# Second attention and second expert stage in one block, with the first 16 expert tiles dealt between the last batches' chains

## What was changed

The two blocks of the second layer become one. Once the first 12 batches are counted, a first table deals out 16 tiles that are already full; a second table deals out the other 23 from the final counts, starting where the first one stopped. The steps for the last batch, and the two routing steps behind it, are written out by hand on each engine, with the steps of the first tiles dealt between their pieces. The expert stage's buffers take the place of buffers that only the front of the attention uses, and its banks are attention banks. The result row of a tile is computed in step s - 3 instead of s - 2, ahead of the low half of tile s - 1, with four offset buffers instead of two. The table's computation is cut into 14 numbered links, with three additions in place of eight for the running sum; the first layer's table uses it too.

```diff
+EARLY1, HEAD1, FULL_FROM = 16, 15, B - 5
...
-            phase_attn1(nc, a, g)
-            end_of_phase(nc, g)
-            phase_experts1(nc, a, g, out)
+            phase_layer1(nc, a, g, out)
...
+        elif i == 3:
+            ch.mark(tt(scan[:, 1:E1], before[:, 1:E1], before[:, 0:E], ALU.add))
+        elif i == 4:
+            ch.mark(tt(before[:, 2:E1], scan[:, 2:E1], scan[:, 0:E - 1], ALU.add))
+        elif i == 5:
+            ch.mark(tt(before[:, 5:E1], before[:, 5:E1], before[:, 1:5], ALU.add))
+        elif i == 6:
+            ch.mark(v.scalar_tensor_tensor(base, before, -float(P), base, ALU.mult, ALU.add))
+            if self.full:
+                ch.mark(v.tensor_scalar(self.taken, before, float(tiles), float(P), ALU.min, ALU.mult))
+        elif i == 7:
+            ch.mark(v.tensor_copy(steps[:, 0:1], base[:, 0:1]))
+            ch.mark(tt(steps[:, 1:E1], base[:, 1:E1], base[:, 0:E], ALU.subtract))
+            if self.full:
+                ch.mark(tt(self.next_start, self.taken[:, 1:E1], self.taken[:, 0:E], ALU.subtract))
+        elif i == 8:
+            ch.mark(tt(after, tf[:, 0:routed].unsqueeze(2).to_broadcast(full), before.unsqueeze(1).to_broadcast(full), ALU.is_ge))
+            if self.full:
+                ch.mark(tt(self.next_start, self.next_start, self.start, ALU.add))
...
+    def vector_table(self, v, beside=lambda i: None):
+
+        for i in range(self.LINKS):
+            self.vector_link(v, i)
+            beside(i)
...
-                    tile(9 + i)
+                    if i in (4, 9):
+                        tile(9 + i // 9)
...
-def over_tiles(eng, step, n, experts=None, next_weights=None, at=-3):
+def over_tiles(eng, step, n, experts=None, next_weights=None, at=-3, loop=8):
...
-        loops = [(8, 8 + (n - 3 - 8) // 4 * 4, False)]
+        loops = [(loop, loop + (n - 3 - loop) // 4 * 4, False)]
...
     def pool_step(self, pool, s, q):
-        i, p = s - 1, (q - 1) % 2
+        i, y = s - 1, (q - 1) % self.NY
         if within(i, self.tiles):
             pool.wait_ge(self.b2_scaled, i + 1)
-            pool.tensor_tensor(self.yb[p][:], self.yb[p][:], self.tokens[(q - 1) % self.NZ][:, 0:C], ALU.add).then_inc(self.offset_ready, 1)
-
-        i, p = s - 2, (q - 2) % self.NY
+            pool.tensor_tensor(self.yb[y][:], self.yb[y][:], self.tokens[y][:, 0:C], ALU.add).then_inc(self.offset_ready, 1)
+
+        i, p = s - 3, (q - 3) % self.NY
         if within(i, self.tiles):
...
+        i, y = s - 3, (q - 3) % self.NY
+        if within(i, self.tiles) and layer == 1:
+            token = self.tokens[y]
+            v.wait_ge(self.stored[y], count((i - y) * (16 // self.NY)))
+            v.wait_ge(self.offset_ready, i + 1)
+            v.tensor_copy(self.number[y][:], token[:, NUMBER - TOKEN:NUMBER - TOKEN + 1])
+            v.wait_ge(self.y_done, i + 1)
+            v.scalar_tensor_tensor(self.ys[y][:], self.Y[(q + 1) % 2], token[:, SCALE - TOKEN:SCALE - TOKEN + 1], self.yb[y][:], ALU.mult, ALU.add).then_inc(self.y_out, 1)
...
-        i, p = s - 2, q % 2
-        if within(i, self.tiles) and layer == 1:
-            y = (q - 2) % self.NY
-            token = self.tokens[y]
-            v.wait_ge(self.stored[y], count((i - y) * (16 // self.NY)))
-            v.wait_ge(self.offset_ready, i + 1)
-            v.tensor_copy(self.number[y][:], token[:, NUMBER - TOKEN:NUMBER - TOKEN + 1])
-            v.wait_ge(self.y_done, i + 1)
-            v.scalar_tensor_tensor(self.ys[y][:], self.Y[p], token[:, SCALE - TOKEN:SCALE - TOKEN + 1], self.yb[p][:], ALU.mult, ALU.add).then_inc(self.y_out, 1)
...
-def phase_experts1(nc, a, g, out):
-
-    with ExitStack() as c:
-        pb = lambda n: c.enter_context(nc.psum_tensor(f"e1_{n}", [P, 512], F32))
-        ex = Experts(nc, g, on_left(nc, c), 1, out, [[pb(f"first{p}")] for p in range(2)], [pb(f"hidden_cols{p}") for p in range(2)],
-                     [pb(f"y{p}")[:, 0:C] for p in range(2)], None)
-        with nc.Block() as block:
-            @block.sync
...
+        full_table = Table(nc, g, 1, [sb("full_table_space", [P, 1024])[:]], "t1_full", tiles=EARLY1, full=True)
+        table = Table(nc, g, 1, [sb("table_space", [P, 1280])[:]], "t1", tiles=ROUTED1 - EARLY1, at=EARLY1, rest_of=full_table)
+        dummies_padded = sem("dummies_padded")
...
+        ex = Experts(nc, g, on_left(nc, c), 1, out, [[WB], [BC]], [BT, PJ], [SC[:, 0:C], O[:, 0:C]], None)
+        last = B - 1
...
+        def full_rows_written(eng):
+
+            for p in range(2):
+                eng.wait_ge(rt.scattered[p], len(range(p, FULL_FROM + 1, 2)) * T * 16)
...
-                over_batches(sp, -4, step, B - 5)
-                table.pad(sp, range(0, E, 2))
+                over_batches(sp, -4, step, B - 5, stop=B)
+
+                def tile_step(s, q, filling):
+                    ex.sp_step(sp, s, q)
+                sp.wait_ge(s1_turned, B)
+                full_rows_written(sp)
+                sp.wait_ge(full_table.ready, 1)
+                for s in range(-3, 8):
+                    tile_step(s, s % 4, False)
+                table.pad(sp, range(E))
+                for s in range(8, EARLY1 - 3):
+                    tile_step(s, s % 4, False)
                 table.finish(sp)
                 rt.finish(sp, False)
-                sp.wait_ge(biases_in, 32)
                 sp.wait_ge(dummies_padded, 16 * E)
+                sp.wait_ge(table.ready, 1)
+                over_tiles(sp, tile_step, ROUTED1, None, None, EARLY1 - 3, EARLY1)
+                ex.sp_finish(sp)
 
...
+                    if isinstance(n, int) and n == FULL_FROM + 1:
+                        full_table.pool_iotas(pool)
                         table.pool_iotas(pool)
...
-                over_batches(pool, -4, step, B - 5)
+                over_batches(pool, -4, step, B - 5, stop=last)
+
+                def tile_step(s, q, filling):
+                    ex.pool_step(pool, s, q)
+
+                def tile(s):
+                    tile_step(s, s % 4, False)
+                rt.pool_rstd(pool, last - 1)
+                rt.pool_rstd(pool, last)
+                rt.pool_scatter(pool, last - 2, 1)
+                rt.pool_z_low(pool, last - 1, 0)
+                tile(1)
+                tile(2)
+                rt.pool_scatter(pool, last - 1, 0)
+                rt.pool_z_low(pool, last, 1)
+                tile(3)
+                tile(4)
+                tile(5)
+                rt.pool_scatter(pool, last, 1)
+                over_tiles(pool, tile_step, ROUTED1, None, None, 6, EARLY1)
 
...
-                over_batches(act, -1, step)
-                table.pad(act, range(1, E, 2))
+                over_batches(act, -1, step, stop=last)
+                experts = ex.experts_on(act)
+                tile_step = lambda s, q, filling: ex.act_step(act, experts, s, q, filling)
+                run = tile_runner(tile_step, experts)
+
+                def tile(s):
+                    run(s, s % 4, False)
+                z_bank = PT[:].rearrange("p (k s) -> p k s", k=KC)
+                exps(last)
+                prob_columns(last)
+                rt.act_exp(act, last - 2)
+                full_rows_written(act)
+                act.wait_ge(full_table.ready, 1)
+                tile(0)
+                tile(1)
+                rt.act_cols(act, last - 1, z_bank)
+                rt.act_z_high(act, last - 1, 0, False)
+                rt.act_tokens(act, last - 1, 0)
+                tile(2)
+                tile(3)
+                rt.act_exp(act, last - 1)
+                rt.act_cols(act, last, z_bank)
+                rt.act_z_high(act, last, 1, False)
+                rt.act_tokens(act, last, 1)
+                tile(4)
+                tile(5)
+                tile(6)
+                rt.act_exp(act, last)
+                for s in range(7, HEAD1):
+                    tile(s)
+                act.wait_ge(table.ready, 1)
+                over_tiles(act, tile_step, ROUTED1, experts, None, HEAD1, EARLY1)
...
+                    if within(n - 2, B):
+                        rt.vector_slots(v, n - 2, q, prefix, table_beside_slots if isinstance(n, int) and n == FULL_FROM + 3 else None)
+                    if isinstance(n, int) and n == FULL_FROM + 2:
+                        full_table.vector_numbers(v)
+                    if isinstance(n, int) and n == FULL_FROM + 3:
+                        for i in range(12, Table.LINKS):
+                            full_table.vector_link(v, i)
                         table.vector_numbers(v)
...
-                over_batches(v, -4, step, B - 5)
-                table.vector_table(v)
+                over_batches(v, -4, step, B - 5, stop=last)
+                experts = ex.experts_on(v)
+                run = tile_runner(lambda s, q, filling: ex.vector_step(v, experts, s, q, filling), experts)
+
+                def tile(s):
+                    run(s, s % 4, False)
+
+                def beside_early(i):
+                    if i == 3:
```

(184 more changed lines are left out.)

21 lines of the change are left out of this document (1 added, 20 removed).

## The computation

```python
x = x + jnp.tanh(g_xattn[0]) * _L0_xattn_ref(ctx_768, _layernorm(x), mask_BxS2_bk0, ...)
x = x + jnp.tanh(g_ffn[0]) * _L0_ffn_ref(_layernorm(x), ...)          # 8 experts, 2 per token, and one shared
x = x + jnp.tanh(g_xattn[1]) * _L1_xattn_ref(_layernorm(x), ctx_768, ctx_768, ...)
x = x + jnp.tanh(g_ffn[1]) * _L1_ffn_ref(_layernorm(x), ...)

def _L1_ffn_ref(hidden_states, w_red, wg, W1, b1, W2, b2):            # 8 experts, 1 per token
    x_red = x @ w_red
    logits = x_red @ wg_n.T                                           # wg_n: rows of wg at norm 1
    gates = jax.nn.softmax(logits, axis=1)
    scores = jnp.max(gates, axis=1)
    idx = jnp.argmax(gates, axis=1)
    h = gelu(x @ W1[idx] + b1[idx])                                   # 256 -> 512
    o = h @ W2[idx] + b2[idx]                                         # 512 -> 256
    return o * scores[:, None]
```

## The kernel as it stood

| | us |
|---|---|
| median of 3 runs | 1178.34 (1176.99 to 1180.85) |
| the profiled execution, its own time | 1176.32 |
| its span in the trace | 1174.5 |
| PE busy | 1021.7 (87%) |
| PEld busy | 806.7 (69%) |
| DVE busy | 725.8 (62%) |
| ACT busy | 593.2 (51%) |
| POOL busy | 475.6 (40%) |

### Its profile

How to read it: one execution, slowest core, us unless ns; L and a number is a source line. 1 busy time by engine, 2 the same in 40 slices (tenths; PEclk the granted TensorE clock), 3 DMA queues, 4 the chain that set the end, 5 groups by cost and what they waited for, 6 DMA issues and landing times. The chain is left out here.

```text
span 1174.5 us, 29574 instructions
## 1 busy us (share of the span) xinstructions
PE 1021.7 (87%) x7991; PEld 806.7 (69%) x7992; DVE 725.8 (62%) x2331; ACT 593.2 (51%) x1354; POOL 475.6 (40%) x588
## 2 busy tenths in 40 slices
PE   2899999999999977999999999956887888359997
PEld 1687777777777765777777777745676667336774
DVE  4667777878777764634444443324788887625554
ACT  3566666666767644444454544422444445124553
POOL 2445656656666542100000000015577675415554
PEclk9899999999999998999999999986999999679999
DMA  4113221112221113454444443333644331255452
GB/s 140 34 39 106 78 80 60 63 59 78 77 78 57 45 66 84 132 120 129 125 129 125 128 127 86 81 99 99 235 139 132 112 122 54 95 117 121 123 129 57
DMA packets 153539, 116.28 MB, mean 99 GB/s; under 512 B 87695, under 2 KB 141249, under 8 KB 153218
## 3 DMA queue, kind: packets, MB, share of 16 engines
q1 hardware_dynamic: 112658, 57.98, 18.5%
q10 hardware_dynamic: 30240, 28.11, 8.0%
q0 software_dynamic: 10576, 29.41, 7.5%
HBM read 51.82 MB, written 45.92 MB: 83 GB/s over the span
## 5 line engine op out<-in xcount | busy, mean ns | idle before, releaser
L1308 PE MATMUL a_out<-a_v_ones,a_probs 128*128 128x65 f32 x1024 | 138.8, 279 | 0.0
L1308 PEld LDWEIGHTS a_out<-a_v_ones,a_probs 128*128 128x128 f32 x1024 | 125.1, 193 | 14.7 <-issue 14.7
L524 POOL DMA_INDIRECT z_rows<-r_z_halves,r_slot_idx x96 | 95.5, 995 | 73.5 <-issue 31.4
L1845 POOL IOTA a_first_numbers<- 128x2 int32 x1 | 0.1, 129 | 299.5 <-POOLq L71 299.5
L876 ACT ACTIVATE a_probs<-a_scores,a_latent_bias,a_k_scales 128x256 f32<-128x256 f32 x128 | 65.2, 560 | 94.9 <-PE a_scores L1294 71.9
L1613 PE MATMUL a_front<-w_high,e_z_cols 128*128 (+1 forms) x416 | 89.0, 316 | 8.1 <-DMA e_z_cols<-z_rows 7.0
L1613 PE MATMUL a_scores<-w_high,e_z_cols 128*128 (+1 forms) x408 | 85.9, 312 | 1.3 <-DMA e_z_cols<-z_rows 1.3
L1633 PE MATMUL a_out<-w_high,e_hidden_high 128*128 (+3 forms) x309 | 84.5, 274 | 2.6 <-DVE e_hidden_low L1703 1.8
L1633 PE MATMUL a_out<-w_high,e_hidden_low 128*128 (+3 forms) x309 | 84.2, 272 | 0.0
L1633 PE MATMUL a_out<-w_low,e_hidden_high 128*128 (+3 forms) x309 | 84.1, 272 | 0.0
L1753 POOL DMA_INDIRECT a_y_chosen<-y_rows,a_slots x64 | 64.1, 1002 | 37.8 <-issue 22.9
(11 more groups left out here) (352 smaller groups left out, 3121.7 us busy)
## 6 DMA issues: line engine op xcount, KB each, us to landing
y_rows<-e_y_rows ACTq DMA_DIRECT2D x103, 128.0 KB
w_stage<-in_v ACTq DMA_DIRECT2D x64, 128.0 KB, 2.4
w_stage_first<-in_w SPq DMA_DIRECT2D x18, 352.0 KB
a_ctx_in<-in_ctx SPq DMA_DIRECT2D x32, 192.0 KB, 3.1
e_token_rows<-z_rows ACTq DMA_DIRECT2D x39, 129.0 KB
residual<-in_x SPq DMA_DIRECT2D x16, 256.0 KB, 3.0
z_rows<-r_z_halves SPq DMA_DIRECT2D x16, 256.0 KB, 2.2
a_y_shared<-y_rows SPq DMA_DIRECT2D x16, 256.0 KB, 2.8
```

What stands on the lines that cost most here:

```text
L524: pool.indirect_dma_start(self.rows, bass.IndirectOffsetOnAxis(ap=self.idx[p][:, k, t:t + 1], axis=0), self.zrow[p][:, t, :], None).then_i ...
L1308: ins = pe.matmul(O[t][:, h * (D + 1):(h + 1) * (D + 1)], pm[x][:, jt, t * P:(t + 1) * P], va[p][:, jt, h, :], start=i + x == 0, stop=i + ...
```

## Forecast, written ahead of the run

Nothing was taken to be at its peak where the change acts; the gain was the earlier start alone: 38 us less 7 for attention products is 31, less 7 for imperfect overlap is 24, so 1154 us, between 1143 and 1165.

## On the chip

New time over old: 0.9902, so faster.

The changed kernel takes 1168.30 us (median of 4 runs, 1166.48 to 1169.21) against 1178.57 us (median of 4 runs of the kernel before): a ratio of 0.9902, 95% interval 0.9879 to 0.9925. It is faster by about 10 us, where 24 were forecast, and lies above the forecast range of 1143 to 1165.

What follows compares the result with a forecast made beforehand.

Steps and rivals of the forecast that it cites:

- The earlier start: Ahead of the expert stage: tile 0 can start at about 1002, when the last batch's scores are done, 38 us earlier.
- The work that TensorE keeps: On TensorE: no expert product goes away; attention products left after 1000, about 7 us at full clock, now share it with tiles.
- the result row a step later: In the expert stage: result rows a step later change nothing where TensorE is already full.
- The loss by imperfect overlap: In the early part: TensorE and VectorE wait for each other; 7 us given to that and ScalarE's exp and gelu changes.
- two equally full engines: In the early part: TensorE has 56 us of work, VectorE 56 us too, from 27.5 of chains and 29 for 16 tiles.
- The slower kernel that the forecast named: Seven dealt attention pieces each stall TensorE 5 us or more, clock near half: about 1184 us; slower given 0.03.

## Review

### Why the forecast of 1154 us was too low

Stretches are counted here from the start of the last batch's score products (997.31 us in the kernel before, 999.20 in the changed one) to the end of the execution: 177.2 us before, 167.8 after. The last slots are the last batch's slot indices, the end of its routing chain.

**The earlier start: right.** Tile 0 was forecast for about 1002 us, 38 us ahead of before. It began at 1003.97, 36.5 us ahead.

**The work that TensorE keeps: right.** No product went away, about 7 us of attention products share the stretch, and the full stage runs at the same 3.04 us a tile before and after. That the result row a step later would change nothing there fits this pace; no run moved it by itself.

**The loss by imperfect overlap, put at 7 us: this step failed.** From tile 0's first product to tile 11's the kernel before took 35.48 us and the changed kernel 60.87, 25.4 more. The forecast had 14 more, 7 for the attention products and 7 for the overlap, so the loss was about 18 us in place of 7. Another 3.6 us passed behind tile 11's first product, 2.0 of them up to tile 12's (5.06 us where it was 3.07, at a granted clock of 0.58 behind the wait for its load); the forecast had nothing there. With both, it would have been 1169. The reason given with the 7 us, two equally full engines, was wrong as well: the 27.5 us counted for VectorE's chains was elapsed time, of which VectorE was busy for 18.75. In the 60.87 us VectorE was busy for 36.10 and TensorE for 44.51. Neither was full; both waited in their fixed orders. The slower kernel that the forecast named, with stalls of 5 us or more at each dealt attention piece, didn't come: TensorE's longest wait at such a piece was 3.12 us.

**Main cause: the early tiles hardly ran beside the chains, and the padding held up tile 11.** With all chains put ahead of all tiles in the same single block, the kernel took 170.6 us from the last batch's scores to the end, against 167.8 dealt and 177.2 before the change. So of the 9.4 us won in that stretch, 6.6 come with the boundary's removal, and dealing tiles between the chains adds 2.8, a difference that the times (ratios of 0.9926 and 0.9902) don't show clear of noise. The last slots stood 45.4 us behind the scores when dealt, 26.6 undealt; the seven tile steps ahead of them in VectorE's order are worth 21.3 us at full pace, and the sum, 47.9, is nearly reached. The same wait of TensorE for tile 11's load behind the padding, about 5 us, stood in both.

Two losses were shown in the traces by taking them away:

- ScalarE made a tile's high half behind the next tile's gelu, so VectorE waited 10.2 us in ten tile steps for it, 8.5 of them ahead of the final counts, with the chain's next link behind it in its order. In the full stage of the kernel before VectorE waited 1.31 us a tile there, and TensorE was full all the same (the row below). With the two swapped on ScalarE alone, the kernel took 160.7 instead of 167.8 us from the last scores, 1164.79 us in all, a ratio of 0.9833 against 0.9902. The last slots came only 2.8 us earlier and the padding 4.5, much less than the waits taken away. About 2 of the 7 us came in the full stage, so not all of this is the early tiles'.
- SyncE wrote the eight paddings, 8.55 us, once the final counts were out, ahead of tile 11's load, and TensorE waited 5.05 us. With the writes two loads later alone, the stretch took 162.3 us and the kernel 1164.34 us, ratio 0.9863. This wait was not in the forecast at all: it put the padding at nothing once the block's end was gone, though the writes had only moved into SyncE's queue of loads, all eight of them. In the kernel before SyncE and ScalarE wrote four each, in 4.56 and 4.77 us side by side.

```profile
1088.69 0.69 DVE L1703 TENSOR_TENSOR e_hidden_low<-e_hidden_cols,e_hidden_high 128x512 f16<-128x512 f32 x1 [1.31 <-ACT e_hidden_high L1675]
```

With both taken away the trace shows 154.1 us, 13.7 below the changed kernel, where the two alone gave 7.1 and 5.5; 177.2 - 24 = 153.2 was forecast. The median was 1157.97 us, 10 us below the changed kernel's. The times alone don't show the two losses adding up: that kernel's ratio, 0.9833 (0.9807 to 0.9860), is the ratio with the high half first alone, and its profiled execution was the fastest of four.

**What did not cause it.** The steps of tiles 3 and 5 inside the links that choose an expert on VectorE: with both moved behind the choices the stretch took the same 167.8 us, and waits at one place came back at another.

**What stays open.** What dealing is worth when no load waits behind the padding: with the writes moved ahead of tile 4's load in the undealt kernel, TensorE waited 3.39 us there instead. How much the clock took: the granted clock averaged 0.84 from 1003.97 to 1064.84, and tile 4's six first products took 2.56 us at the low level (0.50 granted, 1.2 GHz), where tile 12's took 1.29 at the high one. The low stretches came behind TensorE's waits, and no run changed the clock by itself. An estimate from the trace: TensorE was busy for 44.51 us in that stretch and for 33.09 between the same tiles before; about 7 of the 11.4 us more are attention products, so about 4 are slower products, and the other 14 of the 25.4 us are idle time. How much ScalarE's changes between exp and gelu took: the trace has five table loads of 1.28 us from 1011 to 1047, one in the same stretch before. One of them starts when tile 7's bias is done (1045.85), and the gelu behind it is the one for which TensorE waited 2.58 us. With all chains ahead of the tiles there was one load only, but that run changed everything else in the order too; with the two losses taken away together all five were still there.

```profile
1024.02 1.28 ACT L434 ACT_TABLE_LOAD   x1
...
1031.41 1.28 ACT L1702 ACT_TABLE_LOAD   x1 [0.86 <-DVE e_act_out L1723]
...
1045.85 1.28 ACT L1702 ACT_TABLE_LOAD   x1 [2.40 <-DVE e_act_out L1723]
```

The Trainium skill, "ScalarE activation tables: per-element evaluation and per-set limits", section "What a function is on this engine", puts two functions of different sets one table load of 1283 ns apart; the trace agrees, with 1.28 us each time. The Trainium skill, "Perfetto Trace Analysis", section "Optimization Strategy", says that a kernel whose busiest engine changes over time may gain by interleaving the stages. Here interleaving gained 2.8 us of trace time as it was first done, not clear of noise in the times.

### What to carry to other kernels

Before work is dealt between two latency chains, look for waits inside its pieces that cost nothing in its own full stage: in a fixed order the chain's next link stands behind them. Shares of busy time don't show this; the waits by line do. Their sum is not the gain: here 8.5 us of them stood ahead of the final counts, and without them the padding started 4.5 us earlier. And when a barrier is taken out, follow each thing that stood at it to its new place in a queue, and ask what stands behind it.

### What the runs showed of the hardware that was not expected

Eight padding writes, each to an address read from a table, take SyncE 8.55 us, 1.07 us each, and the load behind them starts only after the last; that load took another 5.35 us to land. There are four load buffers. TensorE waited for the first load behind the writes 5.05 us ahead of tile 11, 4.86 with all chains ahead of the tiles, 3.31 with the high half first, and 3.39 ahead of tile 4 when the writes stood there. With the writes two loads later it waited for none, and with both edits 0.46 us ahead of tile 13.
